# LayerNorm statistics of two sequences in one instruction, in a two-layer conditioned attention kernel

## The chip, the cores and the metric

The kernel runs on one core of one Trainium2 chip. The metric is the device time of one execution in microseconds (us). Three runs of the kernel before gave a median of 139.39 us (139.23 to 139.45).

## The reference

Two layers of the same form are applied one after the other to x, 32 sequences of 128 positions and 128 channels. Layer 0 has 16 heads and layer 1 has 8; they differ in how keys are masked.

```python
xn = layernorm(x) * norm_scale + norm_bias
q, k, v = xn @ Wq + bq, xn @ Wk + bk, xn @ Wv + bv     # k and v masked
q = softmax(q, over the channels of a head)
k = softmax(k, over the positions)
attn = einsum('bhse,bhsd->bhed', k, v)                  # per head
y = einsum('bhtd,bhed->bhte', q, attn)
scale, shift = split(silu(cond) @ film_W + film_b, 2)
h = layernorm(y) * (1 + scale) + shift
x = x + silu(h) @ W_out + b_out
```

Each layer thus has two layer norms, one of x and one of y, each over the 128 channels of a position.

## The kernel before, in words

A tile has the 128 positions of a sequence on the partitions and its 128 channels in the free dimension. Work goes by units of four sequences (the first two units of layer 0 and the last two of layer 1 have two): units 0 to 8 are layer 0, units 9 to 17 are layer 1. `UNITS` and `G` (lines 16 to 24) say so. All x stay in SBUF, in `xs`: layer 0 reads one half of it and writes its result into the other, which layer 1 reads.

One unit passes through these steps, each a small function that issues its instructions on one engine and joins them by semaphores:

- VectorE takes the mean and variance of x: `x_sums_a` and `x_sums_b` issue one bn_stats for each sequence (128 elements in, six numbers out), and `x_stat_of` one bn_aggr for each, which makes mean and variance of the six.
- ScalarE writes variance plus epsilon and minus the mean into `x_adj` (`adjust`, lines 661 and 662). GpSimd raises to the power -0.5 (`x_rstd_of`, line 316) and normalises (`x_norm`, line 325, one tensor_scalar for each sequence).
- TensorE transposes xn, ScalarE and VectorE split it into a high and a low half-precision part (`x_high`, `x_low`), and TensorE forms q, k and v. VectorE takes maxima (`q_max`, `k_max`), ScalarE exponentials; GpSimd, for some units ScalarE, divides k by its sum (`k_norm`, line 351). `attn_of` masks the product of k and v by heads.
- `y_of` multiplies, `y_scale` (VectorE) writes y into `y_sb`. Its statistics are again VectorE's (`y_sums_of`, line 586; `y_stat_of`, line 594), `y_adjust` ScalarE's, root and norm GpSimd's (`y_rstd_of`, line 333; `y_norm`, line 342). For the last two units, 16 and 17, VectorE makes `y_adj` and the norm itself (`y_adjust_dve`, `y_norm_dve`, line 504) and GpSimd the root only.
- TensorE transposes y, ScalarE applies the scale and shift (`film`) and tanh, VectorE forms the silu `h_t` (`silu`, line 554) from `tanh_t` and `u_t`, TensorE multiplies by W_out, and VectorE adds x (`residual`). In layer 1 SyncE then stores the unit.

No planner runs in the program: the order of the steps is written out by hand for each engine as a list of calls, at the end of the block of that engine, and each engine works strictly down its list. The table `ELSEWHERE` (line 27) says which units of a step are done by another engine than the usual one; `wait` uses it to pick the semaphores. At the start TensorE also issues matmuls whose result nobody uses (`turn`, line 786): four at first and four more between the first steps. Before the first unit VectorE also forms `pick`, a reduction over `ident` with a stride of 32 elements (line 388):

```python
nc.vector.tensor_reduce(pick[:, :], ident[:, :].rearrange("r (p b) -> r b p", b=NSEQ), AX.X, ALU.max)
```

Of the kernel before, what the change touches and what calls it, by code (L numbers as in the profile page):

```python
# [9 lines left out]
ALU = mybir.AluOpType  # L10
# [16 lines left out]
ELSEWHERE = {"yadj": {"dve": (16, 17)}, "z": {"dve": (16, 17)}, "ekn": {"act": (3, 6, 10, 13)}}  # L27
# [8 lines left out]
def cond_attention(nc, x, cond, mask0, mask1, vectors, weights, emb_w, out):  # L36
# [3 lines left out]
    with ctx:  # L40
# [6 lines left out]
        def sem(name):  # L47
# [52 lines left out]
        x_sums = [sb(f"x_sums{p}", [128, G, 6]) for p in range(XS)]  # L100
        x_stat = [sb(f"x_stat{p}", [128, G, 2]) for p in range(XS)]
# [18 lines left out]
        y_sums = two("y_sums", [128, G, 6])  # L120
        y_stat = two("y_stat", [128, G, 2])
# [21 lines left out]
        names = ("xsums xstat xadj xrstd xnorm xt xh xl qm qmax qmaxt qmaxT qc eq k kmax kexp krsum ekn ekt ek "  # L143
                 "v vs kv at y qrsum ynorm ysums ystat yadj yrstd z zt u th h out res dout")
# [114 lines left out]
        def _(pool):  # L259
# [113 lines left out]

        @block.vector
        def _(dve):
# [100 lines left out]
            def x_sums_a(u):  # L476
                wait(dve, "xstat", u + 1 - XS)
                x_sums_of(u, range(UNITS[u][2] // 2))

            def x_sums_b(u):  # L480
                x_sums_of(u, range(UNITS[u][2] // 2, UNITS[u][2]), True)

            def x_stat_of(u):
                wait(dve, "xsums", u + 1)
                wait(dve, "xadj", u + 1 - XS)
                wait(dve, "xnorm", u + 1 - XS)
                for i in range(UNITS[u][2]):
                    last = nc.vector.bn_aggr(x_stat[u % XS][:, i, :], x_sums[u % XS][:, i, :])
                last.then_inc(S["xstat"], 1)

            def y_adjust_dve(u):
                p, n = u % 2, UNITS[u][2]
                wait(dve, "ystat", u + 1)
                wait(dve, "yrstd", u - 1)
                nc.vector.tensor_scalar(y_adj[p][:, 1, 0:n], y_stat[p][:, 0:n, 1], EPS, 1.0, ALU.add, ALU.mult  # L495
                                        ).then_inc(S["yadj_dve"], 1)

            def y_norm_dve(u):
# [4 lines left out]
                for i in range(n):  # L503
                    last = nc.vector.tensor_scalar(yn[u % DEEP][:, i, :], y_sb[p][:, one(i)], y_stat[p][:, i, 0:1],
                                                   y_rstd[p][:, i:i + 1], ALU.subtract, ALU.mult)
# [76 lines left out]
            def y_sums_of(u):  # L582
                wait(dve, "ynorm", u + 1)
                wait(dve, "ystat", u - 1)
                for i in range(UNITS[u][2]):
                    last = nc.vector.bn_stats(y_sums[u % 2][:, i, :], y_sb[u % 2][:, one(i)])  # L586
                last.then_inc(S["ysums"], 1)

            def y_stat_of(u):
                wait(dve, "ysums", u + 1)  # L590
                wait(dve, "yadj", u - 1)
                wait(dve, "z", u - 1)
                for i in range(UNITS[u][2]):
                    last = nc.vector.bn_aggr(y_stat[u % 2][:, i, :], y_sums[u % 2][:, i, :])
# [21 lines left out]
            attn_of(0); x_sums_b(5); x_sums_a(6); q_max(2); q_rsum_of(0); k_rsum_of(2); x_stat_of(5); x_sums_b(6)
            x_low(3); y_scale(0); attn_of(1); y_sums_of(0); y_stat_of(0); film_columns(); q_rsum_of(1); k_max(3)
            y_scale(1); q_max(3); x_stat_of(6); x_sums_a(7); x_sums_a(8); x_low(4); x_sums_b(7); k_rsum_of(3)
            attn_of(2); y_sums_of(1); k_max(4); y_stat_of(1); x_stat_of(7); silu(0); q_max(4); fold_weights(1, QKV)
            q_rsum_of(2); x_sums_b(8); attn_of(3); x_stat_of(8); k_rsum_of(4); y_scale(2); residual(0); x_low(5)  # L620
            y_sums_of(2); q_rsum_of(3); y_stat_of(2); q_max(5); low_weights(1, QKV); k_max(5); x_low(6); silu(1)
            y_scale(3); y_sums_of(3); attn_of(4); k_rsum_of(5); residual(1); q_max(6); y_stat_of(3); x_sums_a(9)
            k_max(6); q_rsum_of(4); x_sums_b(9); x_stat_of(9); y_scale(4); x_low(7); silu(2); k_rsum_of(6)
            y_sums_of(4); y_stat_of(4); attn_of(5); k_max(7); residual(2); q_max(7); x_sums_a(10); q_rsum_of(5)
# [413 lines left out]
```

## Time and profile before

| | us |
|---|---|
| median of three runs | 139.39 |
| the profiled execution | 139.38 |
| its span | 137.4 |
| VectorE (DVE) busy | 122.3 |
| GpSimd (POOL) busy | 118.0 |
| ScalarE (ACT) busy | 111.3 |
| TensorE (PE) busy, matmuls overlapping | 128.4 |

The span is the time from the first to the last event of the profiled execution; the run's own time has 2.0 us more. Busy time counts instructions of an engine that run at the same time once. The duration of one instruction overlaps with its neighbours on the same engine, so the distance of starts, not the duration, says what an instruction costs in a row.

### The profile page before, as it was taken

To read this page: it belongs to the slowest core of one execution; us is meant where nothing else is said; L and a number is where in the kernel's file an instruction comes from. 1 tells how busy PE (TensorE), PEld (TensorE's weight loads), DVE (VectorE), ACT (ScalarE), POOL (GpSimd) and SP (SyncE) were. 2 spreads that over 40 slices of the span, in tenths; PEclk is the share of its full clock that TensorE was granted. 3 is DMA by queue.
4 is the path that set the end of the run, shared out by engine and by line. 5 is a ranking of instruction groups with operands and counts; after the bars stand their busy time and mean duration, and the time that the engine had idled before them with its cause. 6 is when DMAs were issued, how large, how long until landed. Compare 5 with 4: busy or idle time off the path is not lost.

```text
span 137.4 us, 4101 instructions
## 1 busy us (share of the span) xinstructions
PE 128.4 (93%) x1147; PEld 108.5 (79%) x1147; DVE 122.3 (89%) x454; ACT 111.3 (81%) x413; POOL 118.0 (86%) x240
## 2 busy tenths in 40 slices
PE   6899999999999999999799999999999999989762
PEld 2557797678988798889598889779798989988531
DVE  3889987989999999999979998989999799899951
ACT  3248663999798999979769999999999999896830
POOL 7899995889999999999999999999987899878110
PEclk9999999999999999999999999999999999999998
DMA  3699300000000000000000000000001002111333
GB/s 112 178 290 324 86 5 0 5 0 0 5 2 5 0 2 0 5 0 2 0 5 2 2 5 0 2 0 0 5 25 54 5 0 79 58 56 46 100 115 92
DMA packets 9768, 5.74 MB, mean 42 GB/s; under 512 B 476, under 2 KB 9618, under 8 KB 9746
## 3 DMA queue, kind: packets, MB, share of 16 engines
q1 hardware_dynamic: 9666, 5.46, 13.5%
q8 instruction: 9, 0.15, 0.4%
q14 instruction: 13, 0.11, 0.3%
q10 hardware_dynamic: 80, 0.03, 0.1%
HBM read 3.39 MB, written 2.10 MB: 40 GB/s over the span
## 4 chain that ended last, share of the span: by engine, by line
POOL 58%; issue 16%; PE 13%; DVE 4%; ACT 3%; DMA 2%; POOLq 1%; ACTq 1%
POOL yn L342 18%; POOL xn L325 14%; POOL y_rstd L333 10%; POOL ekn_t L351 9%; POOL x_rstd L316 6%; DMA mask_i<-in_mask_dram 2%; PE b_kv L928 1%; PE b_out L831 1%; PE b_xt L841 1%; ACT ek_t L717 1%; PE b_y L941 1%; POOLq L40 1%; DVE x_sums L472 1%; PE b_out L802 1%; PE b_v L949 1%
## 5 line engine op out<-in xcount | busy, mean ns | idle before, releaser
L325 POOL TENSOR_SCALAR xn<-xs,x_adj,x_rstd 128x128 f32<-128x128 f32 x64 | 29.5, 472 | 1.0
L342 POOL TENSOR_SCALAR yn<-y_sb,y_adj,y_rstd 128x128 f32<-128x128 f32 x60 | 28.6, 488 | 1.0
L707 ACT ACTIVATE u_t<-b_v,film_b,film_a 128x128 f32<-128x128 f32 x64 | 24.6, 478 | 3.6 <-PE b_v L949 3.2
L717 ACT ACTIVATE ek_t<-b_k,k_nmax 128x128 f32<-128x128 f32 x64 | 22.9, 386 | 0.4 <-DVE k_nmax L540 0.3
L333 POOL TENSOR_TENSOR y_rstd<-y_adj,neg_half 128x4 f32<-128x4 f32 (+1 forms) x18 | 17.7, 982 | 5.7 <-DVE y_adj L495 3.7
L941 PE MATMUL b_y<-attn,eq_t 128*128 128x144 f32 (+1 forms) x128 | 19.0, 289 | 0.5 <-DVE attn L525 0.4
L351 POOL TENSOR_SCALAR ekn_t<-ek_t,k_rsum 128x128 f32<-128x128 f32 x48 | 16.9, 367 | 2.5 <-DVE k_rsum L562 2.4
L966 PEld LDWEIGHTS b_out<-w_raw,h_t 128*128 128x128 f32 x128 | 16.7, 191 | 1.5 <-DVE h_t L554 0.9
L966 PE MATMUL b_out<-w_raw,h_t 128*128 128x128 f32 x128 | 17.4, 276 | 0.5 <-DVE h_t L554 0.3
L316 POOL TENSOR_TENSOR x_rstd<-x_adj,neg_half 128x4 f32<-128x4 f32 (+1 forms) x18 | 16.9, 940 | 0.9 <-ACT x_adj L662 0.9
L941 PEld LDWEIGHTS b_y<-attn,eq_t 128*128 128x128 f32 x128 | 16.5, 190 | 1.0 <-DVE attn L525 0.6
L472 DVE BATCH_NORM_STATS2 x_sums<-xs 128x6 f32<-128x128 f32 x64 | 14.7, 272 | 1.6 <-DMA xs<-in_x_dram 1.5
L717 ACT ACTIVATION_READ_ACCUMULATOR ek_t<-b_k,k_nmax 128x1 f32 x64 | 14.3, 225 | 0.0
L586 DVE BATCH_NORM_STATS2 y_sums<-y_sb 128x6 f32<-128x128 f32 x64 | 14.0, 278 | 0.2
L525 DVE TENSOR_TENSOR attn<-b_kv,same_head 128x512 f32<-128x512 f32 (+1 forms) x18 | 11.1, 619 | 2.6 <-PE b_kv L928 2.5
L601 DVE TENSOR_TENSOR xs<-b_out,xs 128x512 f32<-128x512 f32 (+1 forms) x18 | 11.1, 616 | 1.8 <-PE b_out L966 1.6
L697 ACT ACTIVATE eq_t<-b_q 128x512 f32<-128x512 f32 (+1 forms) x18 | 10.4, 580 | 2.6 <-PE b_q L892 2.6
L692 ACT ACTIVATE xh_t<-b_xt 128x512 f16<-128x512 f32 (+1 forms) x18 | 10.4, 579 | 2.5 <-PE b_xt L841 2.4
L540 DVE TENSOR_REDUCE k_nmax<-b_k 128x4 f32<-128x512 f32 (+1 forms) x18 | 11.1, 615 | 1.4 <-PE b_k L862 1.4
L514 DVE SCALAR_TENSOR_TENSOR xl_t<-b_xt,xh_t 128x512 f16<-128x512 f32 (+1 forms) x18 | 11.2, 620 | 0.8 <-ACT xh_t L692 0.6
L554 DVE SCALAR_TENSOR_TENSOR h_t<-tanh_t,u_t 128x512 f32<-128x512 f32 (+1 forms) x18 | 11.8, 654 | 0.1
L547 DVE TENSOR_REDUCE q_nmax<-b_q 128x64 f16<-128x512 f32 (+3 forms) x18 | 11.1, 615 | 0.7 <-PE b_q L872 0.7
(134 smaller groups left out, 373.9 us busy)
## 6 DMA issues: line engine op xcount, KB each, us to landing
xs<-in_x_dram SPq DMA_DIRECT2D x7, 256.0 KB, 4.0
out_dram<-xs SPq DMA_DIRECT2D x7, 256.0 KB, 2.3
w_emb<-in_emb_w_dram SPq DMA_DIRECT2D x1, 512.0 KB, 6.0
w_raw<-in_weights_dram SPq DMA_DIRECT2D x2, 192.0 KB, 4.6
xs<-in_x_dram SPq DMA_DIRECT2D x2, 128.0 KB, 2.3
out_dram<-xs SPq DMA_DIRECT2D x2, 128.0 KB, 1.8
out_bias_rep<-in_vectors_dram SPq DMA_DIRECT2D x1, 128.0 KB, 6.3
w_raw<-in_weights_dram SPq DMA_DIRECT2D x2, 64.0 KB, 5.5
```

Source lines behind the costliest of these rows:

```text
L316: nc.gpsimd.tensor_tensor(x_rstd[p][:, 0:n], x_adj[p][:, 1, 0:n], neg_half[:, 0:n], ALU.pow).then_inc(S["xrstd"], 1)
L325: last = nc.gpsimd.tensor_scalar(xn[p][:, i, :], slots(u)[:, i, :], x_adj[u % XS][:, 0, i:i + 1], x_rstd[u % XS][:, i:i + 1], ALU.add, ALU ...
L333: nc.gpsimd.tensor_tensor(y_rstd[p][:, 0:n], y_adj[p][:, 1, 0:n], neg_half[:, 0:n], ALU.pow).then_inc(S["yrstd"], 1)
L342: last = nc.gpsimd.tensor_scalar(yn[u % DEEP][:, i, :], y_sb[p][:, one(i)], y_adj[p][:, 0, i:i + 1], y_rstd[p][:, i:i + 1], ALU.add, ALU.mult)
L351: last = nc.gpsimd.tensor_scalar(ekn_t[p][:, one(i)], ek_t[p][:, one(i)], k_rsum[p][:, i:i + 1], 1.0, ALU.mult, ALU.mult)
L472: ins = nc.vector.bn_stats(x_sums[u % XS][:, i, :], slots(u)[:, i, :])
L554: nc.vector.scalar_tensor_tensor(out=wide(h_t[p], u), in0=wide(tanh_t[p], u), scalar=1.0, in1=wide(u_t[p], u), op0=ALU.add, op1=ALU.mult). ...
L586: last = nc.vector.bn_stats(y_sums[u % 2][:, i, :], y_sb[u % 2][:, one(i)])
L707: last = nc.scalar.activation(u_t[u % 2][:, one(i)], b_z[:, one(i)], ACT.Identity, bias=film_b[:, col:col + 1], scale=film_a[:, col:col + 1])
L717: last = nc.scalar.activation(ek_t[p][:, one(i)], b_k[:, one(i)], ACT.Exp, bias=k_nmax[p][:, i:i + 1], accum_out=k_sum[p][:, i:i + 1])
L941: last = mm(b_y[:, i, 0:w], eq_t[p][:, one(i)], attn[l][p][:, i, :], start=True, stop=True)
L966: last = mm(b_out[:, one(i)], h_t[p][:, one(i)], w_raw[:, l, O], start=False, stop=(i == n - 1))
```

## The change

The statistics of two sequences are taken by one bn_stats over 256 elements. bn_stats keeps separate sums of the elements at even and at odd places of its input. The input is now read as element 0 of the first sequence, element 0 of the second, element 1 of the first, and so on (`pair`), so the six numbers out are count, mean and the sum of squared deviations of each of the two. bn_aggr is gone, and with it the tiles `x_sums` and `y_sums` and their semaphores; the division of the squared deviations by 128 is done by the instruction that adds epsilon. `x_sums_a`, `x_sums_b` and `x_stat_of` become `x_stat_a` (the first pair of a unit of four) and `x_stat_b` (the last pair); `y_sums_of` and `y_stat_of` become one `y_stat_of`. The waits on `xadj` and `xnorm` of the unit four before, which stood ahead of the aggregation, now stand ahead of the statistics.

The norm of y of units 3, 6, 9 and 12 goes from GpSimd to VectorE; the root of these units stays on GpSimd. The lists of all four engines are new; TensorE's has `turn(4)` at its head and none of the four `turn(1)`.

```diff
-ELSEWHERE = {"yadj": {"dve": (16, 17)}, "z": {"dve": (16, 17)}, "ekn": {"act": (3, 6, 10, 13)}}
+ELSEWHERE = {"yadj": {"dve": (16, 17)}, "z": {"dve": (3, 6, 9, 12, 16, 17)}, "ekn": {"act": (3, 6, 10, 13)}}
...
-        x_sums = [sb(f"x_sums{p}", [128, G, 6]) for p in range(XS)]
-        x_stat = [sb(f"x_stat{p}", [128, G, 2]) for p in range(XS)]
+        x_stat = [sb(f"x_stat{p}", [128, G, 3]) for p in range(XS)]
...
+        def pair(ap, i):
+            return ap[:, i:i + 2, :].rearrange("p s d -> p d s")
+
+        def pair_stat(stat, i):
+            return flat(stat[:, i:i + 2, :])
...
-            def x_sums_of(u, which, last=False):
+            def x_stat_of(u, firsts):
                 if of(u) == 0:
                     dve.wait_ge(x_in[u], 16)
                 else:
                     wait(dve, "res", made_by(u) + 1)
-                for i in which:
-                    ins = nc.vector.bn_stats(x_sums[u % XS][:, i, :], slots(u)[:, i, :])
-                if last:
-                    ins.then_inc(S["xsums"], 1)
...
                 wait(dve, "xadj", u + 1 - XS)
                 wait(dve, "xnorm", u + 1 - XS)
-                for i in range(UNITS[u][2]):
-                    last = nc.vector.bn_aggr(x_stat[u % XS][:, i, :], x_sums[u % XS][:, i, :])
-                last.then_inc(S["xstat"], 1)
+                for i in firsts:
+                    last = nc.vector.bn_stats(pair_stat(x_stat[u % XS], i), pair(slots(u), i))
+                return last
+
+            def x_stat_a(u):
+                x_stat_of(u, range(0, UNITS[u][2] - 2, 2))
+
+            def x_stat_b(u):
+                x_stat_of(u, (UNITS[u][2] - 2,)).then_inc(S["xstat"], 1)
...
-                for i in range(UNITS[u][2]):
-                    last = nc.vector.bn_aggr(y_stat[u % 2][:, i, :], y_sums[u % 2][:, i, :])
+                for i in range(0, UNITS[u][2], 2):
+                    last = nc.vector.bn_stats(pair_stat(y_stat[u % 2], i), pair(by_seq(y_sb[u % 2][:, :]), i))
                 last.then_inc(S["ystat"], 1)
...
-                nc.scalar.activation(adj[:, 1, 0:n], stat[:, 0:n, 1], ACT.Copy, bias=EPS)
-                nc.scalar.activation(adj[:, 0, 0:n], stat[:, 0:n, 0], ACT.Copy, scale=-1.0).then_inc(S[name + "adj"], 1)
+                nc.scalar.activation(adj[:, 1, 0:n], stat[:, 0:n, 2], ACT.Copy, bias=EPS, scale=1.0 / D)
+                nc.scalar.activation(adj[:, 0, 0:n], stat[:, 0:n, 1], ACT.Copy, scale=-1.0).then_inc(S[name + "adj"], 1)
...
-            turn(4); vector_transpose(); fold_bias(0); fold_shift(0, QK); turn(1); x_transposes(0)
+            turn(4); vector_transpose(); fold_bias(0); fold_shift(0, QK); x_transposes(0); fold_shift(0, VV)
```

VectorE, from y of unit 6 on, before. A digit at the end of a tile's name is its buffer (y of an even unit has 0); x_sums3 is x of unit 11.

```order
L576 TENSOR_TENSOR y_sb0<-b_y,q_rsum0 128x512
L540 TENSOR_REDUCE k_nmax0<-b_k 128x4
L514 SCALAR_TENSOR_TENSOR xl_t1<-b_xt,xh_t1 128x512
L601 TENSOR_TENSOR xs<-b_out,xs 128x512
L586 BN_STATS y_sums0<-y_sb0 128x6 x4
L562 RECIPROCAL k_rsum0<-k_sum0 128x4
L472 BN_STATS x_sums3<-xs 128x6 x2
L594 BN_AGGR y_stat0<-y_sums0 128x2 x4
L554 SCALAR_TENSOR_TENSOR h_t0<-tanh_t0,u_t0 128x512
L547 TENSOR_REDUCE q_nmax1<-b_q 128x32
L540 TENSOR_REDUCE k_nmax1<-b_k 128x4
L472 BN_STATS x_sums3<-xs 128x6 x2
```

The same place after the change.

```order
L575 TENSOR_TENSOR y_sb0<-b_y,q_rsum0 128x512
L513 SCALAR_TENSOR_TENSOR xl_t1<-b_xt,xh_t1 128x512
L586 BN_STATS y_stat0<-y_sb0 128x6 x2
L593 TENSOR_TENSOR xs<-b_out,xs 128x512
L481 BN_STATS x_stat3<-xs 128x6
L546 TENSOR_REDUCE q_nmax1<-b_q 128x32
L524 TENSOR_TENSOR attn0_1<-b_kv,same_head0 128x4x128
L539 TENSOR_REDUCE k_nmax1<-b_k 128x4
L561 RECIPROCAL k_rsum0<-k_sum0 128x4
L553 SCALAR_TENSOR_TENSOR h_t1<-tanh_t1,u_t1 128x512
L481 BN_STATS x_stat0<-xs 128x6
L503 TENSOR_SCALAR yn0<-y_sb0,y_stat0,y_rstd0 128x128 x4
```

Two statistics of y stand where four and an aggregation of four stood, one of x where two stood, and the norm of y of unit 6 is the last row.

GpSimd, around the root of y of unit 9 (y_rstd1, first row), before.

```order
L333 TENSOR_TENSOR y_rstd1<-y_adj1,neg_half 128x4
L316 TENSOR_TENSOR x_rstd2<-x_adj2,neg_half 128x4
L342 TENSOR_SCALAR yn1<-y_sb1,y_adj1,y_rstd1 128x128 x4
L325 TENSOR_SCALAR xn0<-xs,x_adj2,x_rstd2 128x128 x4
L351 TENSOR_SCALAR ekn_t0<-ek_t0,k_rsum0 128x128 x4
```

The same place after the change.

```order
L340 TENSOR_TENSOR y_rstd1<-y_adj1,neg_half 128x4
L323 TENSOR_TENSOR x_rstd2<-x_adj2,neg_half 128x4
L332 TENSOR_SCALAR xn0<-xs,x_adj2,x_rstd2 128x128 x4
L358 TENSOR_SCALAR ekn_t0<-ek_t0,k_rsum0 128x128 x4
L340 TENSOR_TENSOR y_rstd0<-y_adj0,neg_half 128x4
```

The four instructions that write yn1 are gone from this list.

VectorE, the tail from the statistics of y of unit 17 (y_sums1) on, before.

```order
L586 BN_STATS y_sums1<-y_sb1 128x6 x2
L601 TENSOR_TENSOR xs<-b_out,xs 128x512
L594 BN_AGGR y_stat1<-y_sums1 128x2 x2
L554 SCALAR_TENSOR_TENSOR h_t1<-tanh_t1,u_t1 128x512
L495 TENSOR_SCALAR y_adj1<-y_stat1 128x2
L554 SCALAR_TENSOR_TENSOR h_t0<-tanh_t0,u_t0 128x256
L504 TENSOR_SCALAR yn1<-y_sb1,y_stat1,y_rstd1 128x128 x2
```

The same place after the change.

```order
L586 BN_STATS y_stat1<-y_sb1 128x6
L593 TENSOR_TENSOR xs<-b_out,xs 128x512
L494 TENSOR_SCALAR y_adj1<-y_stat1 128x2
L553 SCALAR_TENSOR_TENSOR h_t1<-tanh_t1,u_t1 128x512
L553 SCALAR_TENSOR_TENSOR h_t0<-tanh_t0,u_t0 128x256
L503 TENSOR_SCALAR yn1<-y_sb1,y_stat1,y_rstd1 128x128 x2
```

y_adj1 stood behind h_t of unit 15 (h_t1) and now stands ahead of it.

## Rows read from the trace of the kernel before

**Rows 1.** The page, part 1: busy us, share of the span, instructions.

```profile
PE 128.4 (93%) x1147; PEld 108.5 (79%) x1147; DVE 122.3 (89%) x454; ACT 111.3 (81%) x413; POOL 118.0 (86%) x240
```

**Rows 2.** Stretches: length, busy PE, PEld, DVE, ACT, POOL; granted clock; DMA.

```profile
0.00:20.00 20.00, 17.63 (x121) 12.38 (x121) 16.16 (x80) 10.93 (x44) 17.79 (x46) 1.00 0.57 171
20.00:120.00 100.00, 98.83 (x938) 86.26 (x938) 93.55 (x334) 90.50 (x342) 93.86 (x184) 1.00 0.03 9
120.00:137.40 17.40, 11.97 (x94) 9.82 (x91) 12.59 (x42) 9.84 (x28) 6.36 (x12) 0.97 0.29 84
```

**Rows 3.** The page, part 4: the chain that ended last, by engine.

```profile
POOL 58%; issue 16%; PE 13%; DVE 4%; ACT 3%; DMA 2%; POOLq 1%; ACTq 1%
```

**Rows 4.** Groups by line and shape: busy us, mean ns; idle us before.

```profile
L586 DVE BATCH_NORM_STATS2 y_sums<-y_sb 128x6 f32<-128x128 f32 x64 | 14.0, 278 | 0.2
L594 DVE BATCH_NORM_AGGREGATE y_stat<-y_sums 128x2 f32<-128x6 f32 x64 | 6.1, 154 | 0.2
L488 DVE BATCH_NORM_AGGREGATE x_stat<-x_sums 128x2 f32<-128x6 f32 x64 | 6.0, 152 | 0.1
```

**Rows 5.** VectorE in order of time: start us, us from first start to last end.

```profile
47.13 0.86 DVE L586 BATCH_NORM_STATS2 y_sums<-y_sb 128x6 f32<-128x128 f32 x4
48.02 0.38 DVE L594 BATCH_NORM_AGGREGATE y_stat<-y_sums 128x2 f32<-128x6 f32 x4
...
50.85 0.47 DVE L472 BATCH_NORM_STATS2 x_sums<-xs 128x6 f32<-128x128 f32 x2
51.24 0.54 DVE L568 RECIPROCAL q_rsum<-b_y 128x64 f32<-128x64 f32 x1
...
52.63 0.37 DVE L488 BATCH_NORM_AGGREGATE x_stat<-x_sums 128x2 f32<-128x6 f32 x4
52.92 0.67 DVE L525 TENSOR_TENSOR attn<-b_kv,same_head 128x512 f32<-128x512 f32 x1
```

**Rows 6.** Line 472 (ns min/median/max); groups by shape, as in rows 4.

```profile
L472 DVE BATCH_NORM_STATS2 x_sums<-xs x64: 227/275/294, 3.0 to 103.7; 128x6 f32<-128x128 f32 x64
...
L472 DVE BATCH_NORM_STATS2 x_sums<-xs 128x6 f32<-128x128 f32 x64 | 14.7, 272 | 1.6 <-DMA xs<-in_x_dram 1.5
L540 DVE TENSOR_REDUCE k_nmax<-b_k 128x4 f32<-128x512 f32 x14 | 9.4, 672 | 1.1 <-PE b_k L862 1.1
...
L540 DVE TENSOR_REDUCE k_nmax<-b_k 128x2 f32<-128x256 f32 x4 | 1.7, 416 | 0.3 <-PE b_k L862 0.3
...
L388 DVE TENSOR_REDUCE pick<-ident 128x32 bf16<-128x128 f32 x1 | 0.4, 352 | 0.0
```

**Rows 7.** The two norms of y, groups as in rows 4.

```profile
L342 POOL TENSOR_SCALAR yn<-y_sb,y_adj,y_rstd 128x128 f32<-128x128 f32 x60 | 28.6, 488 | 1.0
...
L504 DVE TENSOR_SCALAR yn<-y_sb,y_stat,y_rstd 128x128 f32<-128x128 f32 x4 | 1.2, 341 | 0.6 <-POOL y_rstd L333 0.6
```

**Rows 8.** VectorE's tail in order of time; in brackets waited us and for what.

```profile
129.35 0.66 DVE L554 SCALAR_TENSOR_TENSOR h_t<-tanh_t,u_t 128x512 f32<-128x512 f32 x1
...
129.92 0.16 DVE L495 TENSOR_SCALAR y_adj<-y_stat 128x2 f32<-128x2 f32 x1
...
...
131.08 0.60 DVE L504 TENSOR_SCALAR yn<-y_sb,y_stat,y_rstd 128x128 f32<-128x128 f32 x2 [0.59 <-POOL y_rstd L333]
```

**Rows 9.** VectorE in order of time: the aggregation of y of unit 3.

```profile
42.78 0.37 DVE L594 BATCH_NORM_AGGREGATE y_stat<-y_sums 128x2 f32<-128x6 f32 x4
```

**Rows 10.** GpSimd and VectorE in order of time, 40 to 48 us.

```profile
40.78 1.73 POOL L325 TENSOR_SCALAR xn<-xs,x_adj,x_rstd 128x128 f32<-128x128 f32 x4
...
45.86 2.26 POOL L325 TENSOR_SCALAR xn<-xs,x_adj,x_rstd 128x128 f32<-128x128 f32 x4
...
46.42 0.68 DVE L554 SCALAR_TENSOR_TENSOR h_t<-tanh_t,u_t 128x512 f32<-128x512 f32 x1
```

**Rows 11.** TensorE in order of time: 512 columns early and later.

```profile
6.55 0.63 PE L786 MATMUL b_y<-sixty_fourth 128*128 128x512 f16 x1
...
14.39 0.38 PE L856 MATMUL b_k<-xh_t,w_hi 128*128 128x512 f16 x1
```

More of the change, by code:

```diff
@@ L494, in y_adjust_dve @@
                 wait(dve, "yrstd", u - 1)
[L495 removed]
+                nc.vector.tensor_scalar(y_adj[p][:, 1, 0:n], y_stat[p][:, 0:n, 2], 1.0 / D, EPS, ALU.mult, ALU.add
                                         ).then_inc(S["yadj_dve"], 1)
@@ L503, in y_norm_dve @@
                 for i in range(n):
-                    last = nc.vector.tensor_scalar(yn[u % DEEP][:, i, :], y_sb[p][:, one(i)], y_stat[p][:, i, 0:1],
+                    last = nc.vector.tensor_scalar(yn[u % DEEP][:, i, :], y_sb[p][:, one(i)], y_stat[p][:, i, 1:2],
                                                    y_rstd[p][:, i:i + 1], ALU.subtract, ALU.mult)
@@ L580, in y_scale, with y_stat_of @@
                     ALU.mult).then_inc(S["ynorm"], 1)
-            def y_sums_of(u):
+            def y_stat_of(u):
                 wait(dve, "ynorm", u + 1)
-                wait(dve, "ystat", u - 1)
-                for i in range(UNITS[u][2]):
[L586 to L590, printed above, removed]
                 wait(dve, "yadj", u - 1)
                 wait(dve, "z", u - 1)
-                for i in range(UNITS[u][2]):
-                    last = nc.vector.bn_aggr(y_stat[u % 2][:, i, :], y_sums[u % 2][:, i, :])
+                for i in range(0, UNITS[u][2], 2):
+                    last = nc.vector.bn_stats(pair_stat(y_stat[u % 2], i), pair(by_seq(y_sb[u % 2][:, :]), i))
                 last.then_inc(S["ystat"], 1)
@@ L616, in _ @@
[L616 to L624, printed above, removed]
-            x_sums_b(10); y_scale(5); x_stat_of(10); attn_of(6); k_rsum_of(7); x_low(8); y_sums_of(5); y_stat_of(5)
@@ new lines, in _ @@
+            silu(2); k_max(7); x_stat_b(9); q_max(7); residual(2); x_stat_a(10); silu(3); x_low(8); q_rsum_of(5)
+            y_scale(5); x_stat_b(10); y_stat_of(5); k_rsum_of(7); k_max(8); q_max(8); attn_of(6); residual(3)
+            x_stat_a(11); silu(4); q_rsum_of(6); y_scale(6); x_low(9); y_stat_of(6); residual(4); x_stat_b(11)
+            q_max(9); attn_of(7); k_max(9); k_rsum_of(8); silu(5); x_stat_a(12); y_norm_dve(6); x_low(10)
+            k_rsum_of(9); q_rsum_of(7); y_scale(7); k_max(10); y_stat_of(7); q_max(10); attn_of(8); x_stat_b(12)
@@ new lines, in _ @@
+            residual(5); x_stat_a(13); silu(6); k_rsum_of(10); x_low(11); q_rsum_of(8); y_scale(8); y_stat_of(8)
+            k_max(11); attn_of(9); q_max(11); x_stat_b(13); residual(6); x_stat_a(14); q_rsum_of(9); k_rsum_of(11)
+            x_stat_b(14); y_scale(9); x_low(12); attn_of(10); y_stat_of(9); k_max(12); silu(7); q_max(12)
+            q_rsum_of(10); y_norm_dve(9); x_low(13); y_scale(10); k_rsum_of(12); y_stat_of(10); attn_of(11)
+            k_max(13); residual(7); silu(8); x_stat_a(15); x_stat_b(15); q_max(13); silu(9); q_rsum_of(11)
```

183 lines of the change are left out of this document (85 added, 98 removed).

## The prediction

> **What bounds the kernel now.** I read the page's first part, then the busy time by stretches, then the chain that ended last, then the groups by line, and only then single instructions. The page says that no engine is far ahead: VectorE 122.3 us, GpSimd 118.0, ScalarE 111.3 of a span of 137.4 [rows 1]. An average over the span hides the ends, so the stretches matter more: between 20 and 120 us GpSimd is busy 93.86 of 100 us, VectorE 93.55, ScalarE 90.50; in the first 20 us GpSimd leads with 17.79, and in the last 17.4 us VectorE with 12.59 [rows 2]. The chain that ended last lies on GpSimd for 58% of the span [rows 3], but VectorE is as full in the middle: two engines bound this kernel together, and relieving one alone would leave the other at 93.55 us per 100. A change pays in the middle if it takes work from both, and it pays at most until ScalarE's 90.50 us are the fullest.
>
> TensorE's busy share is as high, but its matmuls overlap, and the chain is on it for 13% only [rows 3]. I do not take it for a bound.
>
> **What the change removes on VectorE.** Before, each of the 64 inputs xs and each of the 64 y has one statistics instruction and one aggregation [rows 4]. What a group costs is read from the start of one instruction to the start of the next, since their durations overlap. y of four sequences: from 47.13 to 48.02 for four statistics, 0.89 us; the four aggregations then hold the engine from 52.63 to 52.92 in the like case of x, 0.29 us; together 1.18. x of four: two halves of 0.39 (50.85 to 51.24) and 0.29, together 1.07 [rows 5]. That is 2.25 us for a unit of four, and 64 sequences are 16 such units, 36.0 us.
>
> **What it adds there.** Per unit of four, four paired statistics of 256 elements each, read in turn from two sequences, so that neighbours in the stream lie 512 bytes apart. No row of before shows that instruction. Its price has a fixed part and a part per element. Four in a row take 0.86 us and one alone 0.272, so one more costs (0.86 - 0.272)/3 = 0.196 us [rows 5, 6]. A contiguous element costs 1.0 ns: reductions of 512 and 256 elements take 672 and 416 ns [rows 6]. So 0.196 us is 0.128 for the elements and 0.068 besides.
>
> - Lower end: strided elements cost the same 1.0 ns. A pair costs 0.068 + 0.256 = 0.324 us, four 1.30.
> - The nearest row is the one that reads with a stride: the pick reduction takes 128 elements of ident, neighbours 128 bytes apart, in 352 ns, where a contiguous statistics instruction of 128 takes 272 [rows 6]. The 80 ns more are 0.6 ns per element, so 1.6 ns. A pair costs 0.068 + 0.410 = 0.478 us, four 1.91.
> - Upper end: the shortest contiguous statistics instruction took 227 ns [rows 6]. With its fixed 99 ns, pick's 352 leave 253 ns for 128 elements, 2.0 ns each. A pair costs 0.580 us, four 2.32.
>
> I take 1.6 ns, from the row that is nearest in kind, and keep both ends. Against 2.25 us this saves 0.95, 0.34 or minus 0.07 us per unit, over 16 units 15.2, 5.4 or minus 1.1 us.
>
> The Trainium skill speaks against the change here (Advanced Engine Details and Errata, SBUF Cachelines): memory lines have 16 bytes, at least two hits on one line are needed to hide its latency, and a different line for each access pays a penalty. By that rule the lower end is out and the time would lie between the sum below and the slower rival; pick's row agrees with the rule, and the page gives no size for it.
>
> **y of units 3, 6, 9 and 12** moves from GpSimd to VectorE. There it is 16 instructions; the existing ones take 341 ns, and two in a row 0.60 us, so 0.26 each in a row [rows 7, 8]: 16 x 0.26 = 4.2 us more on VectorE. GpSimd loses 16 of 60, at 28.6/60 = 0.477 us: 7.6 us [rows 7], and has 110.4 left. The reciprocal root for these units stays on GpSimd.
>
> VectorE's balance is therefore -15.2 + 4.2 = -11.0, -5.4 + 4.2 = -1.2, or +1.1 + 4.2 = +5.3 us, its total 111.3, 121.1 or 127.6.
>
> **What else moves.** ScalarE's adjustments only take other factors: nothing. The moved norm waits on VectorE for GpSimd's root. For unit 3 the statistics started at 42.78 and the root was out when GpSimd went on at 45.86, 3.1 us later [rows 9, 10]. Ahead of the moved norm of unit 3 the new order has eight steps and the two statistics of unit 4, over 4 us of work; for unit 9 it has k_max, silu, q_max and q_rsum, some 2.1 us. So unit 9 may wait up to 1.0 us, with xl_t of unit 13 and y_sb of unit 10 queued behind it and TensorE behind those; the others do not. The paired statistics now wait for the x_adj and xn of four units before, at their first half; in every case an xl_t that itself needs that xn stands ahead of them, so that wait never ends last. Nothing moves on SP's queue.
>
> In the tail, y_adj of unit 17 now stands ahead of h_t of unit 15, which started at 129.35 while y_adj started at 129.92 [rows 8]. So y_adj, GpSimd's root and yn at 131.08 come up to 0.57 us earlier; I take 0.5. At the start the first three units lose an aggregation step of 0.29 each, at best 0.9 us. Against it TensorE loses the four filler matmuls that stood between its first real ones; a 512-column one took 0.63 us at 6.55 and a like one 0.38 at 14.39 [rows 11], as at the lower and the upper of its two levels of 1.2 and 2.4 GHz, though the granted clock is shown as 1.00 over the first 20 us [rows 2]. If the rise comes later by as much as the four fillers filled, 4 x 0.63 = 2.5 us at the most, the matmuls of that time take longer. The start is somewhere from -0.9 to +2.5 us; I take 0, since GpSimd, not TensorE, is the fullest there.
>
> **The sum**, against the profiled execution's 139.38 us (137.4 of span and 2.0 around it; the median of three runs is 139.39). In the middle VectorE stays the fullest at 1.6 ns, with 1.2 us less work. Its idle time between 20 and 120 us is 100 - 93.55 = 6.45 us; with GpSimd 7.6 us lighter its products come earlier. I let a third of the idle go, 2.2 us, not more, since part of it is ended by TensorE, as the 1.1 us ahead of k_nmax [rows 6]. So -1.2 - 2.2 - 0.5 = -3.9: **135.5 us**.
>
> **The rivals.**
> - *Stride costs nothing.* For it: bn_stats may not be limited as a reduction is, and pick ran only once. Against it: pick's row. VectorE then has 111.3 us, as ScalarE, GpSimd 110.4. ScalarE's 90.50 us of the middle would be the fullest; at the density of today's fullest, 93.86 per 100, it needs 96.4, and somewhat denser 95: -5.0, start -0.7, tail -0.6: 133.1 us.
> - *VectorE becomes the only bound* (the other side). At 2.0 ns the paired statistics save nothing and the moved norms come on top: +5.3 us on the engine that is as full as any already. Half of its idle time, 3.2, is absorbed, the tail gives 0.4: +1.7, 141.1 us. It turns slower where VectorE's added work exceeds the 2.2 + 0.5 us of the sum, at about 0.54 us per pair in a row (1.83 ns per element), that is a duration of 0.144 + 0.469 = 0.61 us. For it: pick's row read with the smaller fixed part.
> - *GpSimd gets nothing back.* Four xn took 1.73 us at 40.78, and 2.26 at 45.86, when VectorE's h_t with two inputs from SBUF ran at 46.42 [rows 10]: GpSimd stood still for it. If VectorE's moved norms hold it up in the same way, GpSimd loses 16 x 0.26 = 4.2 of its 7.6 us, and the middle gains 0.5 to 1 instead of 2.2: 137.0 us. The two norms of the tail cannot show it, since GpSimd had no work then. The Trainium skill (SBUF — State Buffer, Who interferes with whom) says that a VectorE instruction with two SBUF inputs, and a tensor_scalar in a mode that uses both ports, excludes GpSimd while it runs; on two inputs the trace agrees (0.53 us more), on the tensor_scalar no run shows it.
>
> **How the numbers follow.** Chances: stride at 1.6 ns with 135.5 us, 0.45 (its own range 133.5 to 138.5); stride free, 0.25; VectorE alone, 0.20; GpSimd held up, 0.10. The range takes the free case from its middle downward by 1.3 us, 131.8, and the upper end up to 140.6, where about half of the slower case begins to be left out; with the ends of the start's cost beside it some 2 in 10 are outside. A measurement of this kernel tells about 0.2% (0.28 us) from no change. Faster by more than that: 0.45 x 0.9 + 0.25 x 0.98 + 0.20 x 0.05 + 0.10 x 0.7 = 0.73; slower: 0.45 x 0.06 + 0.20 x 0.9 + 0.10 x 0.15 = 0.22; the rest, 0.05, within.
>
> **What would show it.** The duration of the paired statistics decides most: 0.55 us is my case, 0.40 the free one, over 0.61 the slower one. VectorE's total should be near 121 us and GpSimd's near 110; a GpSimd at 114 or more, with xn or yn lengthened while VectorE's moved norms run, is the third rival. xl_t of unit 13 should not stand behind a waiting norm of unit 9. I am wrong in kind if the chain that ended last still lies mostly on GpSimd in the middle, or if the time lies in a start that grew by over 1 us.

## The result, and the profile after

The changed kernel took 138.24 us (median of 15 runs, 137.38 to 139.15) against 139.31 us (15 runs) before: ratio 0.9926, 95% interval 0.9898 to 0.9955. It is faster by 1.1 us where 3.9 were forecast. Six of its runs lie near 137.5 us, seven near 138.8 and two between; only one, of the shorter ones, has a trace. That profiled execution took 137.5 us with a span of 134.7. The time of a run less its span was 2.0 us in the profiled execution before; in these 15 runs it is 2.2 to 2.9 us, with a median of 2.45, and the median span is 136.0. So some 0.45 us of what is missing lies outside the span.

The page of the changed kernel, part 1, then the same three stretches as in [rows 2] (length, busy PE, PEld, DVE, ACT, POOL, granted clock, DMA), then part 4:

```profile
PE 127.2 (94%) x1143; PEld 108.3 (80%) x1143; DVE 116.9 (87%) x278; ACT 111.6 (83%) x413; POOL 111.4 (83%) x224
```

```profile
0.00:20.00 20.00, 17.29 (x123) 12.89 (x124) 15.51 (x51) 11.03 (x47) 17.81 (x42) 1.00 0.58 171
20.00:120.00 100.00, 99.72 (x945) 87.15 (x944) 91.25 (x203) 93.21 (x348) 88.81 (x177) 1.00 0.03 7
120.00:134.70 14.70, 10.14 (x79) 8.28 (x77) 10.16 (x26) 7.33 (x20) 4.82 (x7) 0.99 0.37 108
```

```profile
PE 88%; DVE 3%; DMA 3%; issue 2%; SPq 1%; ACT 1%; DVEq 0%
```

VectorE lost 5.4 us of work and GpSimd 6.6 [rows 1], and the chain has left GpSimd (58% in [rows 3]) for TensorE: 88%. Between 20 and 120 us TensorE is busy for 99.72 us. Before it was busy for 98.83 [rows 2], so 1.17 us were idle there, and 0.28 are left.

The groups by line and shape of the changed kernel (columns as in [rows 4]) hold the answer on the disputed price:

```profile
L481 DVE BATCH_NORM_STATS2 x_stat<-xs 128x6 f32<-128x256 f32 x32 | 13.2, 421 | 2.1 <-DMA xs<-in_x_dram 1.9
L586 DVE BATCH_NORM_STATS2 y_stat<-y_sb 128x6 f32<-128x256 f32 x32 | 12.3, 422 | 0.1
...
L503 DVE TENSOR_SCALAR yn<-y_sb,y_stat,y_rstd 128x128 f32<-128x128 f32 x20 | 6.0, 360 | 0.1
```

A paired instruction takes 421 ns; 0.40 us was the free case and 0.55 mine. It is as long as a contiguous reduction of 256 elements, 416 ns [rows 6], but that one reads `b_k`, which lies in PSUM and not in SBUF. A closer comparison is e3 below, whose paired instruction takes 64 elements of each sequence, 128 in all. Its groups:

```profile
L481 DVE BATCH_NORM_STATS2 x_stat<-xs 128x6 f32<-128x128 f32 x32 | 8.9, 286 | 2.4 <-DMA xs<-in_x_dram 2.2
L586 DVE BATCH_NORM_STATS2 y_stat<-y_sb 128x6 f32<-128x128 f32 x32 | 8.0, 286 | 0.1
```

Before, 128 contiguous elements took 272 and 278 ns [rows 4, 6]: reading in turn from two rows 512 bytes apart costs 8 to 14 ns for 128 elements. The group of line 503 also says that the moved norms never wait long on VectorE (0.1 us in all).

### The profile page after: what moved, and what is told of

It is laid out like the page before. It is cut to its first block, busy times and chain, and to the rows that moved or that the text cites. A ratio compares the mean times of both kernels' runs of the same rounds, so it can differ in the third digit from the quotient of the medians.

```text
span 134.7 us, 3921 instructions
## 1 busy us (share of the span) xinstructions
PE 127.2 (94%) x1143; PEld 108.3 (80%) x1143; DVE 116.9 (87%) x278; ACT 111.6 (83%) x413; POOL 111.4 (83%) x224
## 4 chain that ended last, share of the span: by engine, by line
PE 88%; DVE 3%; DMA 3%; issue 2%; SPq 1%; ACT 1%; DVEq 0%
PE b_y L928 12%; PE b_kv L915 11%; PE b_out L953 10%; PE b_v L936 6%; PE b_kv L905 5%; PE b_xt L828 5%; PE b_q L859 3%; PE b_q L875 3%; PE b_k L846 3%; PE b_q L879 3%; PE b_v L891 3%; DMA xs<-in_x_dram 3%; PE b_v L892 3%; PE b_k L843 3%; PE b_v L893 3%; PE b_q L877 3%
## 5 line engine op out<-in xcount | busy, mean ns | idle before, releaser
L332 POOL TENSOR_SCALAR xn<-xs,x_adj,x_rstd 128x128 f32<-128x128 f32 x64 | 28.1, 452 | 1.2
L349 POOL TENSOR_SCALAR yn<-y_sb,y_adj,y_rstd 128x128 f32<-128x128 f32 x44 | 21.8, 507 | 1.1
L358 POOL TENSOR_SCALAR ekn_t<-ek_t,k_rsum 128x128 f32<-128x128 f32 x48 | 17.5, 381 | 2.8 <-DVE k_rsum L561 2.4
L481 DVE BATCH_NORM_STATS2 x_stat<-xs 128x6 f32<-128x256 f32 x32 | 13.2, 421 | 2.1 <-DMA xs<-in_x_dram 1.9
L679 ACT ACTIVATE xh_t<-b_xt 128x512 f16<-128x512 f32 (+1 forms) x18 | 10.1, 563 | 3.0 <-PE b_v L893 1.8
L586 DVE BATCH_NORM_STATS2 y_stat<-y_sb 128x6 f32<-128x256 f32 x32 | 12.3, 422 | 0.1
```

Source lines behind the costliest of these rows:

```text
L332: last = nc.gpsimd.tensor_scalar(xn[p][:, i, :], slots(u)[:, i, :], x_adj[u % XS][:, 0, i:i + 1], x_rstd[u % XS][:, i:i + 1], ALU.add, ALU ...
L349: last = nc.gpsimd.tensor_scalar(yn[u % DEEP][:, i, :], y_sb[p][:, one(i)], y_adj[p][:, 0, i:i + 1], y_rstd[p][:, i:i + 1], ALU.add, ALU.mult)
L358: last = nc.gpsimd.tensor_scalar(ekn_t[p][:, one(i)], ek_t[p][:, one(i)], k_rsum[p][:, i:i + 1], 1.0, ALU.mult, ALU.mult)
L481: last = nc.vector.bn_stats(pair_stat(x_stat[u % XS], i), pair(slots(u), i))
L586: last = nc.vector.bn_stats(pair_stat(y_stat[u % 2], i), pair(by_seq(y_sb[u % 2][:, :]), i))
```

## The experiments

Each kernel is compared with the kernel before on the same chip. Ratios are given with their 95% intervals.

**TensorE or VectorE lightened, in both kernels.** The line taken out of `v_of` is one of three products for v of each sequence; v then lacks the low half of the weights.

```diff
-                    mm(b_v[:, one(i)], xh_t[p][:, one(i)], w_lo[:, l, V], start=False, stop=False)
```

> The changed kernel without the product of xh and the low part of the weights in v (64 of 192 matmuls of v; v is then less exact). In a row such a matmul costs 0.055 us, so TensorE has 3.5 us less to do and no other engine's work changes. Theory T (TensorE's queue sets the pace of the changed kernel from 10 us on): 2 to 3.5 us less than the changed kernel. Theory V (the other three engines and their handing over set it): under 0.7 us less.

> The same cut in the kernel before (v less exact). Theory T with TensorE already nearly full before: 1 to 2.5 us less than before. Theory V, by which VectorE and GpSimd bound the kernel before: under 0.7 us less.

The statistics instructions read only half the columns, in the changed kernel (e3, the first pair of lines) and in the kernel before (e4, the other two):

```diff
-            return ap[:, i:i + 2, :].rearrange("p s d -> p d s")
+            return ap[:, i:i + 2, 0:64].rearrange("p s d -> p d s")
...
-                    ins = nc.vector.bn_stats(x_sums[u % XS][:, i, :], slots(u)[:, i, :])
+                    ins = nc.vector.bn_stats(x_sums[u % XS][:, i, :], slots(u)[:, i, 0:64])
...
-                    last = nc.vector.bn_stats(y_sums[u % 2][:, i, :], y_sb[u % 2][:, one(i)])
+                    last = nc.vector.bn_stats(y_sums[u % 2][:, i, :], y_sb[u % 2][:, i * 128:i * 128 + 64])
```

> The changed kernel with its paired statistics over the first 64 channels of each sequence only (the other 64 channels are left out of mean and variance). VectorE has 64 x 128 elements less, 8.5 us; no other engine changes. Theory T: 0 to 0.7 us less than the changed kernel. Theory V: 2 us less or more.

> The kernel before with its 128 statistics over the first 64 channels only (the other 64 are left out). VectorE has 8.5 us less. Theory T: 0.3 to 1.5 us less than before, about what the change itself gave. Theory V: 3 us less or more.

| kernel | less TensorE | less VectorE |
| --- | --- | --- |
| changed | 0.9693 (0.9648 to 0.9738), 135.56 us | 0.9868 (0.9823 to 0.9913), 138.10 us |
| before | 0.9966 (0.9942 to 0.9990), 139.48 us | 0.9967 (0.9940 to 0.9994), 139.47 us |

Against the changed kernel's own 0.9926 (0.9886 on another chip, below), less TensorE work gave 1.9 to 2.3 points, 2.7 to 3.2 us. The work taken out is 3.5 us by an estimate: 64 products at 0.055 us, the distance of their starts in a row. Taking 7.7 us from VectorE (116.9 to 109.2 busy) gave 0.2 to 0.6 points, which the intervals do not part from nothing. In the kernel before, neither gave more than 0.5 us (e4 took 6.5 us from VectorE). So the changed kernel runs at TensorE's pace.

Its traces show the same in another way. The first product of k over 512 columns (unit 2) ends the start; here it is in the changed kernel and in e9, e7 and e10, which are described below, in this order (start us, us from start to end, engine, line):

```profile
14.76 0.38 PE L843 MATMUL b_k<-xh_t,w_hi 128*128 128x512 f16 x1
15.59 0.38 PE L843 MATMUL b_k<-xh_t,w_hi 128*128 128x512 f16 x1
14.89 0.38 PE L843 MATMUL b_k<-xh_t,w_hi 128*128 128x512 f16 x1
16.50 0.38 PE L843 MATMUL b_k<-xh_t,w_hi 128*128 128x512 f16 x1
```

From there to the end of the span the changed kernel takes 134.7 - 14.76 = 119.9 us, and e3, e7, e9, e12, e14 and e15 take 119.7 to 120.2, wherever between 14.65 and 16.04 us that product starts and however much VectorE has to do. Without the v product it is 118.3 (e1) and 118.4 (e10). There 60 of the 64 products are missing, 3.3 us by the same estimate, and 1.6 us of it show: TensorE is now idle for 1.17 of the 100 us in the middle, where it was 0.28, so something else holds it again. Another 0.7 us of e1's gain lies outside the span: its runs take 1.75 us (median) more than their spans, those of the changed kernel 2.45.

The kernel before does not run at the pace of TensorE or of VectorE alone; its chain without the products (e2) is still on GpSimd:

```profile
POOL 46%; PE 31%; issue 13%; DVE 3%; DMA 2%; ACT 2%; POOLq 1%; ACTq 1%
```

**Parts of the change alone.** In e5 the paired statistics stand in the old lists; in e6 only the four units' norms move; e8 is the changed kernel with these norms back on GpSimd; e13 is e5 and e6 together, so both load changes in the old order and with the old fillers. The lines of e6 for unit 3, on GpSimd's list and on VectorE's:

```diff
-            x_rstd_of(8); y_rstd_of(3); x_norm(8); y_norm(3); x_rstd_of(9); y_rstd_of(4); y_norm(4); x_norm(9)
+            x_rstd_of(8); y_rstd_of(3); x_norm(8); x_rstd_of(9); y_rstd_of(4); y_norm(4); x_norm(9)
...
-            y_sums_of(4); y_stat_of(4); attn_of(5); k_max(7); residual(2); q_max(7); x_sums_a(10); q_rsum_of(5)
+            y_sums_of(4); y_stat_of(4); y_norm_dve(3); attn_of(5); k_max(7); residual(2); q_max(7); x_sums_a(10); q_rsum_of(5)
```

> The paired statistics alone: all four lists of the kernel before, with x_sums_a and x_sums_b turned into x_stat_a and x_stat_b at their places, y_stat_of at the place of y_sums_of, no aggregation, all norms of units 0 to 15 on GpSimd. VectorE has some 15 us less. Theory G (GpSimd's queue sets the pace of the kernel before, VectorE does not, and TensorE is close behind): within 0.8 us of before. My prediction's premise (VectorE bounds together with GpSimd): 2 us less or more. Theory L (the gain is in the new lists): within 0.3 us of before.

> The moved norms alone: the kernel before with its statistics and aggregations, y of units 3, 6, 9 and 12 normalised on VectorE, at places of VectorE's old list some 3 to 5 us behind their statistics. GpSimd has 7.6 us less, VectorE 4.8 us more (127). Theory G: 0.5 to 2 us less than before, as VectorE has that room. The premise that VectorE bounds too: 1 to 4 us more than before. Theory L: within 0.5 us.

> The changed kernel with the norms of y of units 3, 6, 9 and 12 back on GpSimd, each right behind the root or one step after it. GpSimd has 7.6 us more (119), VectorE 4.8 us less (112). Theory G: 0.7 to 3 us more than the changed kernel, about the time of before. Theory T alone (TensorE sets the pace, whoever normalises): within 0.5 us of the changed kernel. Theory L: within 0.5 us of it.

> The kernel before, in its own order and with its filler products, with the paired statistics and with y of units 3, 6, 9 and 12 normalised on VectorE. Theory (each of GpSimd and VectorE holds TensorE up in the kernel before, so only relieving both pays, and the order matters less): ratio 0.980 to 0.990, at or under the changed kernel, chain mostly on TensorE. Rival (the new order is what closes TensorE's row; in the old one its waits stay): 0.995 to 1.005, TensorE under 99.0 of 100 us in the middle.

| kernel | ratio | us | DVE, POOL busy, us |
| --- | --- | --- | --- |
| e5, pairs alone | 0.9975 (0.9946 to 1.0003) | 138.96 | 111.8, 118.6 |
| e6, norms alone | 1.0081 (1.0053 to 1.0110) | 140.59 | 126.1, 110.9 |
| e13, both, old order | 0.9854 (0.9806 to 0.9902) | 137.79 | 115.5, 112.2 |
| e8, changed, norms back | 1.0139 (1.0096 to 1.0183) | 141.11 | 112.5, 117.8 |

Pairs alone take 10.5 us from VectorE and gain next to nothing: GpSimd still has its 118.6 us. Norms alone take 7 us from GpSimd and lose 1.1 us: VectorE is now the full one, as the stretch from 20 to 120 us of e6 shows (its fifth number is VectorE's busy time):

```profile
20.00:120.00 100.00, 98.40 (x924) 85.04 (x924) 96.29 (x348) 88.59 (x335) 85.53 (x167) 1.00 0.03 7
```

Together, in the old order, they gain 1.9 us. Of these three, the gain comes only where both engines have room. e8 has the paired statistics and the new order, and GpSimd has 117.8 us again: it is slower than the kernel before by 1.4 points, and TensorE is idle for 4.2 of the 100 us in the middle (95.80 busy). No run lightened GpSimd without loading VectorE, so that VectorE held the kernel before together with GpSimd, and not GpSimd alone, is not shown. With room on both, TensorE is next; the same stretch of e13, and its chain:

```profile
20.00:120.00 100.00, 99.40 (x946) 87.00 (x946) 90.04 (x204) 91.01 (x345) 88.58 (x170) 1.00 0.03 10
```

```profile
PE 64%; POOL 15%; issue 8%; ACT 5%; DVE 3%; DMA 2%; POOLq 1%; ACTq 1%
```

**The filler products.** e7 puts the four back into the changed kernel (e15 is the same kernel on another chip); e10 does so and leaves out the v product of e1; e14 has seven; e12 has four behind the last product, where they fill nothing; e11 takes them out of the kernel before; e9 is the changed kernel itself.

```diff
-            turn(4); vector_transpose(); fold_bias(0); fold_shift(0, QK); x_transposes(0); fold_shift(0, VV)
-            q_rough(0); x_transposes(1); k_of(0); q_max_transpose(0); q_of(0); v_of(0); x_transposes(2); q_rough(1)
+            turn(4); vector_transpose(); fold_bias(0); fold_shift(0, QK); turn(1); x_transposes(0); fold_shift(0, VV); turn(2)
+            q_rough(0); x_transposes(1); turn(1); k_of(0); q_max_transpose(0); q_of(0); v_of(0); x_transposes(2); q_rough(1)
```

> The changed kernel with four filler matmuls between the first steps of TensorE again. If the loss of the fillers delays the rise of TensorE's clock at the start (512 or 256 columns at the low level until 11.3 us in the changed kernel, until 9.9 us before), the changed kernel gets 0.3 to 1 us faster. Otherwise the fillers cost TensorE up to 1.7 us at a time in which it waits anyway: within 0.4 us.

> The changed kernel itself, as the base of the other three on this chip. Both theories: 0.9926 of the kernel before, 0.990 to 0.996, about 138.3 us; its runs fall into two groups 1.2 us apart.

> The changed kernel with the four filler products put back in front of its first products and without the v product by the low half of the weights (3.5 us of TensorE's row left out of the computation). Theory (TensorE bounds the changed kernel from the first product on, and the fillers give back 1.9 us at the start by themselves): both gains add up, ratio 0.955, 0.950 to 0.960, about 133.0 us. Rival (the fillers and the lighter row remove the same wait, or another engine takes over): 0.965 or more, not much under what either gives.

> The kernel before without its four single filler products; the first four stay. Theory (the fillers are worth near 2 us to any kernel that has this start, by TensorE's clock): ratio 1.010 to 1.015, and 256-column products at 0.42 us until after 11 us instead of 9.9 us. Rival (the start of the kernel before waits for GpSimd and VectorE anyway, so that the fillers matter only where TensorE sets the pace): 0.998 to 1.004.

> The changed kernel with four filler products after its last product, where nothing waits for them. Theory (fillers help by what TensorE does in the first 10 us): as the changed kernel, 0.9926, two groups of times. Rival (what the fillers change is the length and place of the program's instructions, not the clock at the start): near 0.979, one group, as with the fillers in front.

> The changed kernel with seven filler products in front of its first products instead of none, three more than the kernel before has. Theory (the fillers change when TensorE's clock rises; after four the rise is near 10.2 us already in most executions): 0.978 to 0.983, no better than four, with all runs in one group. Rival (TensorE's fillers only fill time and more of them delay the first products): 0.985 or more.

> The changed kernel with the four filler products again, beside the two others on one chip. Theory (the fillers are worth the later rise of the clock, 1.8 us): 0.979, 0.975 to 0.983, lowest runs near 136.3 us, and any single run 1.8 us above them shows 256-column products at 0.42 us until after 13 us. Rival (the earlier result was the chip's, not the fillers'): 0.988 to 0.993, as the changed kernel itself.

| kernel | ratio | us |
| --- | --- | --- |
| e9, changed again | 0.9886 (0.9841 to 0.9931) | 137.99 |
| e12, four at the end | 0.9884 (0.9840 to 0.9928) | 138.11 |
| e7, four in front | 0.9786 (0.9755 to 0.9817) | 136.36 |
| e15, four in front | 0.9771 (0.9731 to 0.9811) | 136.54 |
| e14, seven in front | 0.9800 (0.9750 to 0.9851) | 137.05 |
| e10, four, less TensorE | 0.9682 (0.9613 to 0.9752) | 134.88 |
| e11, before without | 1.0048 (1.0008 to 1.0087) | 140.25 |

Four fillers in front take the changed kernel from 0.9926 and 0.9886 to 0.9786 and 0.9771: 1.3 points or 1.8 us. This gain has two parts. The median span falls from 136.0 (changed) and 135.65 us (e9) to 134.55 (e7) and 134.75 (e15), by 0.9 to 1.45 us. The rest is time outside the span, whose median is 2.45 and 2.44 us in the changed kernel and e9 and 1.82 and 1.83 in e7 and e15. The two profiled executions show it: the spans of the changed kernel and of e7 are 134.7 and 134.8 us, the times 137.5 and 136.52. At the end the fillers give the second part too (1.70 us outside the span in e12) but not the first: its median span is 136.4, and the time is that of the changed kernel. So what happens in the span goes by the place of the fillers; the time outside it goes with the program in a way that no run here separates. Seven do no better than four, and e14's runs lie near 136.6 and near 137.5 us, two each, where I had expected one group. The kernel before loses only 0.7 us without them, where I had expected 1.4 to 2.1; its chain is still on GpSimd for 57%.

What they change in the span is seen in the products of 256 columns. At the lower of TensorE's two levels (1.2 GHz) they start 0.21 us apart and last 0.42, at the upper (2.4 GHz) 0.11 and 0.27. TensorE in order of time in e9 (start us, us from start to end, engine, line):

```profile
10.80 0.42 PE L877 MATMUL b_q<-xl_t,w_hi 128*128 128x256 f16 x1
...
12.93 0.42 PE L843 MATMUL b_k<-xh_t,w_hi 128*128 128x256 f16 x1
13.15 0.34 PE L844 MATMUL b_k<-xh_t,w_lo 128*128 128x256 f16 x1
...
13.44 0.27 PE L849 MATMUL b_k<-xl_t,w_hi 128*128 128x256 f16 x1
```

and in e7:

```profile
9.68 0.42 PE L843 MATMUL b_k<-xh_t,w_hi 128*128 128x256 f16 x1
9.89 0.42 PE L844 MATMUL b_k<-xh_t,w_lo 128*128 128x256 f16 x1
...
10.29 0.27 PE L849 MATMUL b_k<-xl_t,w_hi 128*128 128x256 f16 x1
```

In e7 the rise comes near 10.1 us, in e9 near 13.2, though the granted clock of the first 20 us reads 1.00 in both. The moment also differs between executions of one kernel: in the profiled execution of the changed kernel, which is the kernel of e9, it came between 10.83 and 12.28 us, and that execution was one of the shorter ones (137.5 us). The Trainium skill (TensorE: Matmul & The Clock Gate, What's actually happening) says that the number of products at the lower level varies from run to run of the same kernel; the traces of the changed kernel and of e9 agree. The fillers do not fix the moment: it is 9.6 us in e15 and 14.6 in e10, both with four, and 13.6 in e12, with none in front. That they make an early rise likelier rests on the spans above; each kernel has one trace only.

e10 gives a sign of the price of a late rise within one kernel: three runs took 134.76 to 134.98 us (spans 133.0 to 133.3) and one 136.60 (134.9). The profile is of that one, and in it the products are slow until after 14 us, fillers or not; when the clock rose in the other three no trace tells:

```profile
13.76 0.42 PE L844 MATMUL b_k<-xh_t,w_lo 128*128 128x256 f16 x1
...
14.18 0.42 PE L849 MATMUL b_k<-xl_t,w_hi 128*128 128x256 f16 x1
...
14.72 0.23 PE L892 MATMUL b_v<-w_hi,xl_t 128*128 128x128 f16 x1
```

The interval of e10 excludes the sum of both gains (0.955) and holds the rival's 0.965, which is also the ratio of the medians, 134.88/139.81. Beside e7 it gains some 1.5 us by the product left out, where the changed kernel without fillers gained 2.7 to 3.2. So the two gains in time do not add up. Most of the difference is the time outside the span, which e1 and e7 both save and which can be saved only once (1.69 us are left in e10). In the span the gains nearly add: e10's median is 133.2 us, and 132.4 to 132.9 would be the full sum of e1's 1.85 to 2.2 (its median span is 133.8) and the fillers' 0.9 to 1.45. What holds TensorE once the v product is out, in e1 and e10 alike, was not tried. The version that beats both kernels and computes everything is e7, 136.36 us.

## Why the prediction was wrong, point by point

**The step that failed** is the passage on TensorE: "TensorE's busy share is as high, but its matmuls overlap, and the chain is on it for 13% only", and then "I do not take it for a bound." With it goes the cap that I put on the middle, "at most until ScalarE's 90.50 us are the fullest". [Rows 2] already held a much lower cap. TensorE had 1.17 us idle between 20 and 120 us, and the sum booked 1.2 + 2.2 = 3.4 us there; what came is a fall of the idle time to 0.28, 0.9 us. The sum also kept the 2.0 us around the span, and 2.45 were measured. The overlap is between the end of one product and the start of the next. It does not mean that the row of products has room: in the changed kernel the products of a unit of four take 7.05 us from start to start without a gap. Around 65 us (TensorE in order of time; the second number is the length of the group from first start to last end):

```profile
61.90 0.38 PE L843 MATMUL b_k<-xh_t,w_hi 128*128 128x512 f16 x1
...
62.83 0.22 PE L891 MATMUL b_v<-w_hi,xh_t 128*128 128x128 f16 x1
...
63.50 0.61 PE L828 MATMUL b_xt<-ident,xn 128*128 128x128 f32 x4
63.94 0.38 PE L875 MATMUL b_q<-xh_t,w_hi 128*128 128x512 f16 x1
...
64.81 1.20 PE L928 MATMUL b_y<-attn,eq_t 128*128 128x144 f32 x8
65.85 0.60 PE L905 MATMUL b_kv<-ident,ekn_t 128*128 128x128 f32 x4
66.29 0.60 PE L936 MATMUL b_v<-ident,yn 128*128 128x128 f32 x4
66.72 0.38 PE L843 MATMUL b_k<-xh_t,w_hi 128*128 128x512 f16 x1
...
67.59 1.05 PE L915 MATMUL b_kv<-ek,v_sb 128*128 128x128 f32 x8
68.49 0.39 PE L859 MATMUL b_q<-w_hi,xh_t 128*128 128x128 f16 x4
68.71 0.38 PE L949 MATMUL b_out<-ob,sixty_fourth 128*128 128x512 f16 x1
68.92 1.05 PE L953 MATMUL b_out<-w_raw,h_t 128*128 128x128 f32 x8
69.82 0.22 PE L891 MATMUL b_v<-w_hi,xh_t 128*128 128x128 f16 x1
```

From 61.90 to 69.82 there is no wait. The steps of one unit are the 4.82 us from 61.90 to 66.72 and the 2.23 from 67.59 to 69.82, 7.05 in all. The kernel before has its one long gap of the same region in front of q:

```profile
65.77 0.60 PE L918 MATMUL b_kv<-ident,ekn_t 128*128 128x128 f32 x4
67.21 0.38 PE L888 MATMUL b_q<-xh_t,w_hi 128*128 128x512 f16 x1 [0.84 <-DVE xl_t L514]
```

That gap of 0.84 us is most of the 1.17 that the middle had to give. 16 units of 7.05 us are 112.8 us, and taking another 7.7 us from VectorE did not shorten them: from the first product of 512 columns on, e3 takes 119.7 us and the changed kernel 119.9. TensorE's idle time over the whole span tells the same: 137.4 - 128.4 = 9.0 us before, of them 2.4 in the first 20 us, 1.2 in the middle and 5.4 at the end; in e7, with the fillers, 2.0, 0.3 and 4.5 are left of a span of 134.8. That is 2.2 us less idle time of the 2.6 by which the span is shorter; in the other 0.4 the busy time itself fell, so the idle time is a near cap and not an exact one.

**How the chain could lie on GpSimd all the same.** A chain names who released whom. GpSimd, VectorE and TensorE were all within 7 us of full per 100, and it went by the one that came last, however little. The reading "two engines bound this kernel together" fits e5, e6 and e13, with the rival of GpSimd alone left open, but TensorE stood right behind them.

**The price of a pair.** I took 1.6 ns per strided element from pick's row; the runs show about 1.0, (421 - 286)/128 = 1.05 ns from e3 to the changed kernel: the free case, which had a chance of 0.25. Two pairs in a row take 0.75 us in the changed kernel, so the second starts 0.33 us after the first; 0.324 was the lower end. VectorE's busy time fell by 10.5 us with the pairs alone (e5), between my 5.4 and the 15.2 of the free case; the steps of the pairs that stand singly among other work, which I priced as in a row, were not measured one by one. Pick itself took 356 ns again: what makes it long is not the stride alone, and no run here shows what it is. By the rule of the Trainium skill that I cited (Advanced Engine Details and Errata, SBUF Cachelines) the pair would pay for a new line at each element; the 421 ns, and e3's 286 beside 272 and 278 contiguous, show next to no such payment, and the measurement decides. The price mattered little in the end: e3 halves the elements and gains under 1 us.

**The moved norms.** I priced one in a row at 0.26 us; four took 1.35 us in one group and VectorE grew by 4.4 us from e8 to the changed kernel, against 4.2. GpSimd lost 6.3 us between the same two, not 7.6: its other 44 norms of y went from 475 to 507 ns, 1.4 us in all. In size that is the third rival at a third of its 4.2 us; that the moved norms cause it is not shown, since the kernel before, with none moved, has 488 [rows 7]. Groups of e8, then of the changed kernel:

```profile
L349 POOL TENSOR_SCALAR yn<-y_sb,y_adj,y_rstd 128x128 f32<-128x128 f32 x60 | 27.8, 475 | 1.3
```

```profile
L349 POOL TENSOR_SCALAR yn<-y_sb,y_adj,y_rstd 128x128 f32<-128x128 f32 x44 | 21.8, 507 | 1.1
```

**The start** was put at 0 "since GpSimd, not TensorE, is the fullest there". Without the fillers the span is 0.9 to 1.45 us longer (e7, e15 against the changed kernel and e9). That is inside my ends of -0.9 to +2.5, and a later rise, the reason given there, fits the traces of e7 and e9. The other 0.6 us that the fillers give lie outside the span, where the sum had no term for them. The reason for taking 0 fell with TensorE's part: a start that ends later is paid in full by a row that takes 119.9 us from there on, while e11 lost 0.7 us only.

**The tail** gave what it should. From the products of y of unit 17 to the start of the last products took 133.98 - 126.71 = 7.27 us before and 131.26 - 124.48 = 6.78 after: 0.5 us.

**The sum as it came out**, in steps that were each run: both load changes -1.9 us (e13 against before), the new order about -1.0 (0.9854 to the 0.978 of e7 and e15), the missing fillers +1.8, of which 0.6 are outside the span; together -1.1. The middle step compares kernels that differ in the place of the fillers too.

## What to carry to other kernels

Before a change that relieves engines, add up the idle time of every other engine by stretch, TensorE too: what is idle there is about the most that the stretch can give, whatever the chain says (here 1.17 us, of which 0.9 came). Where several engines are within a few per cent of full, try the parts alone and together; here the two parts gave -0.3 and +1.1 us alone, and -1.9 together. And when a kernel comes to run at TensorE's pace, what was free at the start, such as a late rise of its clock, is paid in full. Compare spans as well as times: here 0.6 us of a gain of 1.8 were not in the span at all.

## What was not expected of the hardware

A statistics instruction that reads two sequences in turn, neighbours 512 bytes apart, takes 421 ns for 256 elements and 286 for 128, where 128 contiguous ones take 272 to 278. The moment at which TensorE's clock rises moved by more than 4 us between executions of kernels with the same fillers (10.1 us in e7, 14.6 in e10), while the granted clock of that stretch read 1.00; the execution of e10 with the late rise took 1.8 us longer than the median of its other runs. The time outside the span, 2.45 us (median) in the changed kernel, is 1.7 to 1.8 in e1, e7, e8, e10, e12, e14 and e15 and 2.6 in e3; no run shows what it depends on.
